# The second layer's first four gate and up groups in one piece of 512 columns

### What does this kernel compute?

```python
def _L0_attn_ref(x, w_gate, w_up, w_down):
    s = jax.nn.silu(jnp.einsum('bsh,ih->bsi', x, w_gate))
    ...
    _, idx = jax.lax.top_k(-jnp.abs(s), k)          # k = 0.5 * 2752
    flat = flat.at[rows, idx.reshape(B * S, k)].set(0.0)
    s = flat.reshape(B, S, I)
    s = s * jnp.einsum('bsh,ih->bsi', x, w_up)
    return jnp.einsum('bsi,hi->bsh', s, w_down)
def _L0_ffn_ref(x, gate_Wq, ...):
    Wg, Wu, Wd = dequantize(gate_Wq, ...), dequantize(up_Wq, ...), dequantize(down_Wq, ...)
    g = jnp.einsum('bsh,ih->bsi', x, Wg)
    u = jnp.einsum('bsh,ih->bsi', x, Wu)
    h = jax.nn.silu(g) * u
    return jnp.einsum('bsi,hi->bsh', h, Wd)
x = x + _layernorm(_L0_attn_ref(_layernorm(x, axis=-1), ...), axis=-1)
x = x + _layernorm(_L0_ffn_ref(_layernorm(x, axis=-1), ...), axis=-1)
```

### What does the change do?

The first four groups become like the others: one pass over all 512 columns. The transposes of tiles 2 and 3 and the waits for their parts now stand ahead of the first group. In each batch 4 x 2 x 24 = 192 matmuls of 256 columns become 96 of 512.

```diff
                 loaded(load_gu(b, 0))
-                for first in range(2):
-                    for t in (2 * first, 2 * first + 1):
-                        n = tp_x(b, t)
-                        pe.wait_ge(lo_done[n % 2], n // 2 + 1)
-                    for n in range(4):
-                        bank, g = gu_group(b, n)
-                        pe.wait_ge(bank_free[bank], g)
-                        last = gate_up(n, first * 2 * P, 2 * P)
-                        if first:
-                            last.then_inc(mm_done[bank], 1)
-                        if first == 0 and n % 2:
-                            x1_transposed(2 + n // 2)
-                for n in range(4, 2 * IB):
-                    if n % 4 == 0:
+                x1_transposed(2)
+                x1_transposed(3)
+                for t in (2, 3):
+                    n = tp_x(b, t)
+                    pe.wait_ge(lo_done[n % 2], n // 2 + 1)
+                for n in range(2 * IB):
+                    if n and n % 4 == 0:
                         loaded(load_gu(b, n // 4))
                     bank, g = gu_group(b, n)
                     pe.wait_ge(bank_free[bank], g)
                     gate_up(n, 0, BTOK).then_inc(mm_done[bank], 1)
```

### What does the profiler show before the change?

How to read it: one execution, slowest core, us unless ns; L and a number is a source line. 1 busy time by engine, 2 the same in 40 slices (tenths; PEclk the granted TensorE clock), 3 DMA queues, 4 the chain that set the end, 5 groups by cost and what they waited for, 6 DMA issues and landing times.

```text
span 2903.9 us, 45463 instructions
## 1 busy us (share of the span) xinstructions
PE 2824.3 (97%) x19848; PEld 1958.7 (67%) x19848; DVE 2015.6 (69%) x2767; ACT 1282.6 (44%) x1306; POOL 291.2 (10%) x297
## 2 busy tenths in 40 slices
PE   7999999899889999999999999999999999999998
PEld 5666666566556787446898544898744589854477
DVE  7577787888789686887987698888689794221102
ACT  6333344784684453455454536626355542011100
POOL 1000000335335400000000000000000000000000
PEclk9999999999999999999999999999999999999999
DMA  5666666645545524323352433243424234222222
GB/s 198 198 237 228 253 249 222 246 157 198 195 157 205 210 95 187 132 111 112 135 190 112 181 126 127 102 170 135 194 87 155 109 123 165 84 107 111 93 115 99
DMA packets 83112, 458.05 MB, mean 158 GB/s; under 512 B 6881, under 2 KB 29665, under 8 KB 57057
## 3 DMA queue, kind: packets, MB, share of 16 engines
q1 hardware_dynamic: 66016, 393.27, 37.2%
q0 software_dynamic: 16896, 61.87, 5.5%
HBM read 347.11 MB, written 108.00 MB: 157 GB/s over the span
## 4 chain that ended last, share of the span: by engine, by line
PE 87%; DVE 5%; DMA 3%; ACT 3%; issue 2%; POOL 0%; SPq 0%; ACTq 0%; DVEq 0%; POOLq 0%
PE psum L1199 84%; PE psum L1189 2%; DMA rows<-in_wg_a 1%; ACT y_rows L620 1%; DVE search_rows L962 1%; DMA search_rows<-s_dram 1%; DMA wgu_dram<-weights 1%; ACT y_rows L578 1%; DVE weights L839 1%; DVE rows L908 0%; DVE search_rows L1004 0%; DVE rows L900 0%; ACT rows L599 0%; ACT y_rows L572 0%; ACT rows L606 0%
## 5 line engine op out<-in xcount | busy, mean ns | idle before, releaser
L1199 PE MATMUL psum<-weights,transposed 128*128 128x256 f16 (+2 forms) x14592 | 1842.4, 289 | 4.9 <-ACT y_rows L614 4.9
L1199 PEld LDWEIGHTS psum<-weights,transposed 128*128 128x128 f16 (+1 forms) x14592 | 1431.4, 98 | 403.1 <-ACT y_rows L614 5.2
L1199 PE MATMUL psum<-transposed,weights 128*128 128x512 f16 (+1 forms) x4608 | 916.3, 362 | 9.7 <-issue 9.7
L1199 PEld LDWEIGHTS psum<-transposed,weights 128*128 128x128 f16 x4608 | 450.9, 98 | 472.4 <-issue 10.3
L620 ACT ACTIVATE junk<-search_rows,candidates 128x2752 uint8<-128x2752 f32 x192 | 496.0, 2584 | 226.7 <-DVE candidates L972 189.3
L962 DVE TENSOR_SCALAR_CACHE_REDUCE junk<-search_rows,candidates 128x2752 uint8<-128x2752 f32 x186 | 572.2, 3077 | 4.3
L1113 DVE SCALAR_TENSOR_TENSOR y_rows<-psum,hb_scales,y_rows 128x512 f32<-128x512 f32 x88 | 66.0, 750 | 308.6 <-PE psum L1199 308.4
L614 ACT ACTIVATE y_rows<-psum,unscales 128x344 f32<-128x344 f32 x256 | 135.4, 540 | 282.2 <-PE psum L1199 278.9
L508 POOL TENSOR_TENSOR rstd<-mean_var,minus_half 128x1 f32<-128x1 f32 x64 | 35.3, 552 | 1837.2 <-DVE mean_var L811 1837.2
L533 POOL TENSOR_TENSOR y_rows<-y_rows,weights 128x344 f32<-128x344 f32 x128 | 181.1, 1426 | 270.7 <-ACT y_rows L614 244.8
L620 ACT ACTIVATE y_rows<-search_rows,candidates 128x2752 uint8<-128x2752 f32 x64 | 165.4, 2584 | 65.1 <-DVE candidates L972 49.0
(11 more groups left out here) (116 smaller groups left out, 1459.6 us busy)
## 6 DMA issues: line engine op xcount, KB each, us to landing
weights<-wgu_dram SPq DMA_DIRECT2D x44, 2048.0 KB, 7.8
weights<-wda_dram SPq DMA_DIRECT2D x16, 2816.0 KB, 10.8
weights<-wdb_dram SPq DMA_DIRECT2D x16, 2816.0 KB, 9.5
s_dram<-y_rows POOLq DMA_DIRECT2D x32, 688.0 KB, 8.3
search_rows<-s_dram SPq DMA_DIRECT2D x16, 1376.0 KB, 8.2
weights<-s_dram SPq DMA_DIRECT2D x32, 688.0 KB, 4.7
su_dram<-y_rows POOLq DMA_DIRECT2D x32, 688.0 KB, 6.4
rows<-su_dram SPq DMA_DIRECT2D x16, 1376.0 KB, 12.0
```

Of the source, the lines that this page charges most:

```text
L1199: last = nc.tensor.matmul(PS[:, 4 + bank, at:at + width], lhs(hx, hw, kb, m), rhs(hx, hw, kb, m), start=n == 0, stop=n == 3 * blocks - 1)
```

### How long did it take before?

| | |
|---|---|
| time, median of 3 runs | 2907.92 us (2907.32 to 2908.55) |
| the profiled execution's own time | 2905.76 us |
| its span | 2903.9 us |
| TensorE matmul (PE) busy | 2824.3 us, 97% |
| VectorE (DVE) busy | 2015.6 us, 69% |
| ScalarE (ACT) busy | 1282.6 us, 44% |
| chain that ended last | PE 87%, DVE 5%, DMA 3%, ACT 3%, issue 2% |
| mean granted TensorE clock | 0.989 |

### Did it help?

Run time went up by 1.3%.

| | before | after |
|---|---|---|
| median | 2908.24 us (2907.32 to 2910.42, 4 runs) | 2948.55 us (2947.54 to 2949.86, 4 runs) |
| ratio | | 1.0134, 95% interval 1.0119 to 1.0148 |
| span of the profiled execution | 2903.9 us | 2946.6 us |
| PE busy | 2824.3 us | 2835.0 us |

The change made the kernel slower by 40.3 us. In the traces the span grew by 42.7 us.

The account below looks back on a forecast made before the run. TensorE was taken to bound the kernel while VectorE prepares the batch's last rows. Moved work of 8.1 us plus 1.7 us of clock a batch, 4 x 9.8 = 39 us, gave 2947 us, between 2938 and 2954.

Parts of the forecast that it names:

- VectorE sets when tile 3 can be transposed: First batch: VectorE finishes tile 3's scaled row only at 1125.67; TensorE stands until then and starts gate_up at about 1129.2.
- What the moved work costs: First four gate_up groups: 20.7 us of products remain instead of 10.5 us, ending 8.1 us later; all batches alike.
- Groups in one piece save almost nothing in themselves: gate_up products: 0.109 us for 256 columns against 0.216 for 512 leaves almost nothing to win.
- The strongest opposite case: Halves' weight loads exposed, about 0.1 us for 96 extra a batch, 38 us, giving 2909 us; faster 0.02, no change 0.02.
- Nothing behind gives it back: Other gate_up products have no idle time before them, so nothing later waits long enough to recover the 8.1 us.
- The clock: Behind TensorE's new gap the clock falls: 1.2 us for products and half a microsecond for slow transposes, 1.7 us a batch.
- The sum: Over four batches, moved work and clock together cost 4 x 9.8 = 39 us, giving 2947 us; slower 0.96.

### Why was the prediction right?

The main cause of the 40.3 us is that TensorE stands idle while VectorE prepares token tile 3. The first halves of four groups, on tiles 0 and 1, had filled that time, and the change moved their work behind it. In the trace TensorE's idle time for VectorE rose by 31.8 us. The rest is TensorE's clock, which the trace shows at its lower level (0.50) behind the longest wait in each batch.

- **VectorE sets when tile 3 can be transposed.** Right. VectorE wrote tile 3's scaled row at the same distance from the down products as before, and TensorE waited 6.6 us for it in each batch. When the same wait was put in front of the products with all of them still in halves, the kernel took 2950.68 us.
- **What the moved work costs.** Right. The prediction had the gate and up products of the first four groups start 2.1 us sooner than the halves on tiles 2 and 3 did, with 20.7 us instead of 10.5 us of products left, a loss of 8.1 us a batch, 32 us in all. With all waits filled by products whose sums are thrown away, so that the clock stayed up, the stretch from the end of the down products to the end of the gate and up products was 12.86 + 228.08 = 240.9 us, of which the filling itself took about 0.1 us. Before, it was 14.84 + 217.84 = 232.7 us. The loss is 8.2 us a batch, and 8.1 us without the filling. As a time this kernel stood 27.6 us above before (22.7 to 32.6).
- **Groups in one piece save almost nothing in themselves.** Right. The strongest opposite case was that each extra weight load was exposed for 0.1 us, which would have paid for the wait. One product of 256 columns took 0.109 us and one of 512 took 0.216 us, so loads were hidden. With groups in one piece that need not wait, because they read tiles 0 and 1 twice and leave out tiles 2 and 3, the kernel took 2895.47 us, 0.48% under before (0.30 to 0.66). Most of that gain is the four waits of 2.42 us, 9.7 us, which this run no longer had. Of 13.1 us in its trace, 1.7 us more are slow products that one batch of the kernel before had, and some 1.7 us are left for the form.
- **Nothing behind gives it back.** Right. The last batch's second down products started 42.7 us later in the trace, all of the span's growth of 42.7 us.
- **The clock.** The mechanism was right and its size too small. 1.7 us a batch were predicted, from a stretch where 3 us behind an idle time held 12 products of 344 columns instead of 20: 1.2 us for products and 0.5 us for transposes. Measured were 0.92 us for transposes (1.97 instead of 1.05) and 1.6, 2.0, 2.7 and 2.9 us for products, by their times of 229.68 to 230.94 us against 228.08 us at full clock, on average 3.2 us a batch and 12.8 us in all. The term that was mis-sized is the length of the slow stretch: it went on for up to 5.7 us of products (twice the 2.86 us lost, at half the clock), and it also held the whole set of transposes. With all the waits filled the kernel took 2937.37 us, 11.2 us less than the change.
- **The sum.** 4 x 8.12 us of lost overlap and 12.8 us of the clock are 45.3 us; 1.7 us of slow products that the kernel before itself had in one batch, and 0.9 us by which the first layer happened to end sooner, come off, which gives the 42.7 us of the traces. The medians differ by 40.3 us, against 39 us predicted. That the number came so close is in part luck: the clock was put 6 us too low, and the 1.7 us, the 0.9 us and the 2.4 us between the traces and the medians, none of them foreseen, took off 5 us.

The two clock levels show in the product times: behind the wait ten products fell into 4 us, 0.43 us apart, at a granted clock of 0.50, and later ones came 0.216 us apart at 1.00. The Trainium skill, "TensorE: Matmul & The Clock Gate", section "Wait — 56ns, not 53.3ns?", gives 426.7 ns for 512 columns at 1.2 GHz and 215.7 ns at 2.4 GHz; the trace agrees with both.

How many groups must be halved follows from the time to be filled. With three halved groups and the fourth in one piece, the wait for tile 3 was 0.3 us a batch and the kernel took 2911.25 us, 0.14% over before (0.01 to 0.26); a fixed price of each group would have made it 2918 us. Of the 5.5 us that it lost in the trace, 3.3 us were the lower clock, in three batches instead of one.

### What carries over to other kernels?

A group of products split in two for no visible gain may be there to fill a wait: look at what its engine would do until the next operand is ready, and price the split by the idle time that would be left without it. Work moved out of a wait costs its own length, less what the consumer starts sooner. On TensorE the low clock behind the idle time can come on top, here another 12.8 us on 32 us of lost overlap, and it is read from the time of the first products behind a wait, not from the mean clock of the kernel (0.989 before, 0.981 after).

### What did the runs show of the hardware?

Short waits lowered the clock too, which I had not expected. The kernel before has the same wait of 2.42 us in each batch. In the first batch the granted clock stayed at 1.00, and so it did in the second and fourth; in the third it fell, and the products behind it took 219.51 us instead of 217.84. The products and then the windows behind the wait, third batch and then first:

```profile
2082.03 219.51 PE L1199 MATMUL psum<-transposed,weights 128*128 128x256 f16 x1056 [2.42 <-issue]
...
1131.32 217.84 PE L1199 MATMUL psum<-transposed,weights 128*128 128x256 f16 x1056 [2.42 <-issue]
```

```profile
2082.03:2085.03 3.00, 3.00 (x20) 2.33 (x21) 0.00 (x0) 0.00 (x0) 0.00 (x0) 0.68 1.03 437
1131.32:1134.32 3.00, 3.00 (x28) 2.69 (x29) 0.00 (x0) 0.10 (x1) 0.00 (x0) 1.00 1.01 431
```

With three groups halved (waits of 0.3 and 2.42 us) the products took 222.07 us in three batches and 220.40 us in one. With the long wait alone filled (1.34, 1.39 and 2.42 us left) they were slow in all four. With all waits filled, none above 0.34 us, they were slow in none. What decides whether a given short wait lowers the clock was not settled. What was shown is that in the changed kernel discarded products in all of the waits prevented it, and they paid for themselves: 2937.37 us instead of 2948.55.
